# Two graph attention layers: picks of edges in three steps, elu as one maximum, and the residual add of twelve blocks on GpSimd

### Which function is being tuned?

```python
x = _layernorm(x + _L0_gnn_ref(x, adj, ...))          # first layer
# second layer: 16 heads of 32 columns
seq = (x @ W_seq).reshape(N, H, DH)
scores = leaky_relu(score1[:, :, None] + score2[:, None, :])
attn = softmax(scores + (1.0 - adj)[None] * MASK_VAL)
hidden = einsum('hij,jhd->ihd', attn, seq).reshape(N, D_IN)
hidden = hidden @ W_out + b_out
x = _layernorm(x + elu(hidden))
```

### What was edited?

`pick_edges` is cut into three steps which run in three successive blocks of the phase of keys, one block earlier to one block later than before; the picks of block 15 and those inside the sparse loop stay whole. The elu was `max(z, 0) + exp(min(z, 0))` in one instruction and `- 1 + x` in the next; it becomes `max(exp(min(z, 0)) - 1, z)` and a plain add. That add is done by GpSimd for blocks 0 to 11, each after the gathers of a block six further on (the last three after those of block 15). The spread of a block on ScalarE is taken one block later.

```diff
--- before.py
+++ after.py
@@ -606,6 +606,9 @@
                         g.indirect_dma_start(out=Grow[:, b % GR, k, :], out_offset=None, in_=seqtab,
                                              in_offset=bass.IndirectOffsetOnAxis(ap=source, axis=0)
                                              ).then_inc(landed, 16)
+                    for j in range(max(0, b - 6), b - 5 if b < NB - 1 else LAST):
+                        pool.wait_ge(z_sum, j + 1)
+                        g.tensor_tensor(x1[:, j, :], zt2[:, j % 2, :], x1[:, j, :], ALU.add).then_inc(z_used, 1)
 
         @block.tensor
         def _(pe):
@@ -1137,7 +1140,7 @@
 
                 act.wait_ge(z_made, b + 1)
                 if b >= 2:
-                    act.wait_ge(z_used, b - 1)
+                    act.wait_ge(z_sum, b - 1)
                 if measured > 0:
                     act.wait_ge(stat, 4 * measured)
                 s.activation(zt[:, b % 2, :], bank(6 + b % 2), ACT.Relu, scale=-1.0).then_inc(z_neg, 1)
@@ -1162,12 +1165,13 @@
             def spread_of(b):
 
                 act.wait_ge(z_used, b + 1)
-                s.activation(zt[:, b % 2, :], x1[:, b, :], ACT.Identity, accum_out=stats[:, b, 0:1]).then_inc(stat, 1)
+                act.wait_ge(z_exp, b + 2)
+                s.activation(zt[:, (b + 1) % 2, :], x1[:, b, :], ACT.Identity, accum_out=stats[:, b, 0:1]).then_inc(stat, 1)
                 act.wait_ge(stat, 4 * b + 1)
                 s.activation(mv[:, b, 0:1], stats[:, b, 0:1], ACT.Identity, scale=-1.0 / D).then_inc(stat, 1)
                 s.activation(stats[:, b, 1:2], stats[:, b, 0:1], ACT.Identity, scale=-float(D) ** -1.5).then_inc(stat, 1)
                 act.wait_ge(stat, 4 * b + 3)
-                s.activation(zt[:, b % 2, :], x1[:, b, :], ACT.Square, bias=stats[:, b, 1:2], scale=float(D) ** -0.5,
+                s.activation(zt[:, (b + 1) % 2, :], x1[:, b, :], ACT.Square, bias=stats[:, b, 1:2], scale=float(D) ** -0.5,
                              accum_out=mv[:, b, 1:2]).then_inc(stat, 1)
 
             def last_roots(lo, hi, k):
@@ -1231,20 +1235,21 @@
                         if b >= 2:
                             copy_turned(b - 2)
                         if b >= 4:
-                            elu_part(b - 4, b - 5)
-                        if b >= 5:
-                            spread_of(b - 5)
+                            elu_part(b - 4, b - 6)
+                        if b >= 6:
+                            spread_of(b - 6)
                         if b >= 2:
                             lay_bias(b - 2)
-                        if b >= 6 and b % 2 == 0:
-                            act.wait_ge(stat, 4 * (b - 4))
-                            last_roots(b - 6, b - 4, b // 2 - 3)
+                        if b >= 7 and b % 2 == 1:
+                            act.wait_ge(stat, 4 * (b - 5))
+                            last_roots(b - 7, b - 5, b // 2 - 3)
                         if b >= 7:
                             norm_of(b - 7)
-                    elu_part(LAST, LAST - 1)
-                    spread_of(LAST - 1)
+                    elu_part(LAST, LAST - 2)
+                    spread_of(LAST - 2)
                     copy_turned(NB - 2)
                     lay_bias(NB - 2)
+                    spread_of(LAST - 1)
                     act.wait_ge(stat, 4 * LAST)
                     last_roots(LAST - 2, LAST, LAST // 2 - 1)
                     norm_of(LAST - 3)
@@ -1818,18 +1823,22 @@
                                          ALU.max, ALU.min))
                     v.tensor_tensor(span[:, b % 2], span[:, b % 2], iota[:, 0:KE * P], ALU.is_equal).then_inc(span_made, 1)
 
-                def pick_edges(c, link):
-
-                    dve.wait_ge(keys_saved, 4 * c + 4)
+                def pick_edges(c, link, steps=(0, 1, 2)):
+
                     sp_ = kbuf[:, c % 2 * 4:c % 2 * 4 + 4].rearrange("p q k c -> p (q k) c")
-                    for q in range(4):
-                        ins = v.scalar_tensor_tensor(spot[:, 0, q * KE:(q + 1) * KE], rowid[:, 0:KE], 2.0,
-                                                     sp_[:, q * KE:(q + 1) * KE, 16], ALU.add, ALU.subtract)
-                    link(ins)
-                    link(v.tensor_tensor(pick[:, 0], kiota.unsqueeze(1).to_broadcast([P, 4 * KE, 16]),
-                                         spot[:, 0].unsqueeze(2).to_broadcast([P, 4 * KE, 16]), ALU.is_equal))
-                    link(v.tensor_tensor(pick[:, 1], pick[:, 0], sp_[:, :, 0:16], ALU.mult))
-                    link(v.tensor_reduce(spot[:, 1], pick[:, 1], X, ALU.add))
+                    if 0 in steps:
+                        dve.wait_ge(keys_saved, 4 * c + 4)
+                        for q in range(4):
+                            ins = v.scalar_tensor_tensor(spot[:, 0, q * KE:(q + 1) * KE], rowid[:, 0:KE], 2.0,
+                                                         sp_[:, q * KE:(q + 1) * KE, 16], ALU.add, ALU.subtract)
+                        link(ins)
+                        link(v.tensor_tensor(pick[:, 0], kiota.unsqueeze(1).to_broadcast([P, 4 * KE, 16]),
+                                             spot[:, 0].unsqueeze(2).to_broadcast([P, 4 * KE, 16]), ALU.is_equal))
+                    if 1 in steps:
+                        link(v.tensor_tensor(pick[:, 1], pick[:, 0], sp_[:, :, 0:16], ALU.mult))
+                        link(v.tensor_reduce(spot[:, 1], pick[:, 1], X, ALU.add))
+                    if 2 not in steps:
+                        return
                     v.tensor_scalar(eidx[:, c * 4 * KE:(c + 1) * 4 * KE], spot[:, 1], -1.0, 0.0, ALU.add, ALU.max)
                     lots = sp_.rearrange("p (q k) c -> p q k c", q=4)
                     v.tensor_tensor(s1e[:, 4 * c:4 * c + 4, H1:].rearrange("p q (k h) -> p q k h", k=KE),
@@ -1851,18 +1860,25 @@
                     make_key_span(b)
                     if b + 2 < NB:
                         sum_rows(b + 2)
-                    if b in (7, 11, 15):
-                        pick_edges(b // 4 - 1, link)
+                    if b in (6, 7, 8, 10, 11, 12):
+                        pick_edges(b // 4 - 1 if b % 4 else b // 4 - 2, link, ((b + 2) % 4,))
+                    if b == NB - 1:
+                        pick_edges(2, link)
                 for b in range(NB - 2, NB):
                     save_scores(b)
 
-                def add_elu(b, link=None):
+                def add_elu(b, link=None, by_pool=0):
 
                     dve.wait_ge(z_exp, b + 1)
-                    v.scalar_tensor_tensor(zt2[:, b % 2, :], bank(6 + b % 2), 0.0, ze[:, b % 2, :], ALU.max, ALU.add).then_inc(z_sum, 1)
+                    if b >= 2:
+                        dve.wait_ge(z_used, b - 1)
+                    v.scalar_tensor_tensor(zt2[:, b % 2, :], ze[:, b % 2, :], -1.0, bank(6 + b % 2), ALU.add, ALU.max).then_inc(z_sum, 1)
+                    if b < by_pool:
+                        return
                     dve.wait_ge(z_sum, b + 1)
-                    v.scalar_tensor_tensor(x1[:, b, :], zt2[:, b % 2, :], -1.0, x1[:, b, :], ALU.add,
-                                           ALU.add).then_inc(z_used, 1)
+                    if b == by_pool > 0:
+                        dve.wait_ge(z_used, b)
+                    v.tensor_tensor(x1[:, b, :], zt2[:, b % 2, :], x1[:, b, :], ALU.add).then_inc(z_used, 1)
                     if link:
                         dve.wait_ge(z_used, b + 1)
                         measure_rows(b, link)
@@ -1871,10 +1887,9 @@
 
                     b, cols = NB - 1, slice(c * D // 2, (c + 1) * D // 2)
                     dve.wait_ge(z_exp, NB + c)
-                    v.scalar_tensor_tensor(zt2[:, b % 2, cols], last_half(c), 0.0, ze[:, b % 2, cols], ALU.max, ALU.add).then_inc(z_sum, 1)
+                    v.scalar_tensor_tensor(zt2[:, b % 2, cols], ze[:, b % 2, cols], -1.0, last_half(c), ALU.add, ALU.max).then_inc(z_sum, 1)
                     dve.wait_ge(z_sum, NB + c)
-                    v.scalar_tensor_tensor(x1[:, b, cols], zt2[:, b % 2, cols], -1.0, x1[:, b, cols], ALU.add,
-                                           ALU.add).then_inc(z_used, 1)
+                    v.tensor_tensor(x1[:, b, cols], zt2[:, b % 2, cols], x1[:, b, cols], ALU.add).then_inc(z_used, 1)
                     dve.wait_ge(z_used, NB + c)
                     dve.wait_ge(var_made, NB + NB - 1 - LAST)
                     link(v.bn_stats(stats[:, b - c, :], x1[:, b, cols]))
@@ -2022,8 +2037,8 @@
                         if b in (2, 6, 10):
                             largest(b // 4 + 1)
                         if b >= 4:
-                            add_elu(b - 4)
-                    add_elu(LAST, late)
+                            add_elu(b - 4, None, LAST)
+                    add_elu(LAST, late, LAST)
                     finish(NB - 1)
                     add_elu(LAST + 1, late)
                     for b in (LAST, LAST + 1):
```

### Where does the old version spend its time?

One profiled execution on the slowest core, in us unless ns is written; L12 is line 12 of the kernel. 1 busy time (PEld: TensorE's weight loads), 2 busy tenths in 40 slices (PEclk: granted clock), 3 DMA queues, 4 the chain that ended last, 5 costly groups with the idle time before them and its releaser, 6 DMA issues.

```text
span 417.3 us, 5223 instructions
## 1 busy us (share of the span) xinstructions
PE 350.5 (84%) x1656; PEld 215.4 (52%) x1656; DVE 321.8 (77%) x816; ACT 200.2 (48%) x449; POOL 185.0 (44%) x178
## 2 busy tenths in 40 slices
PE   0989799779779998999999992559889999999970
PEld 0444554334334455478878781346555566566540
DVE  2999779844459666777786857688799999999762
ACT  3946577147063111355655432012246766757781
POOL 7765636755666010000000004776777878781000
PEclk9999899969989999999999998689999999999995
DMA  7999253333649550193111124765666667663113
GB/s 253 377 378 385 79 200 106 103 101 102 151 129 227 150 151 2 40 364 121 60 54 53 53 78 119 211 182 147 175 183 178 186 198 199 199 206 104 50 52 135
DMA packets 34757, 65.10 MB, mean 156 GB/s; under 512 B 15648, under 2 KB 16800, under 8 KB 32672
## 3 DMA queue, kind: packets, MB, share of 16 engines
q1 hardware_dynamic: 25632, 42.45, 30.4%
q0 software_dynamic: 9088, 22.20, 19.6%
HBM read 53.50 MB, written 8.52 MB: 149 GB/s over the span
## 4 chain that ended last, share of the span: by engine, by line
PE 37%; DVE 34%; ACT 6%; POOL 6%; another core or an unknown queue 5%; issue 5%; DMA 3%; SPq 0%; DVEq 0%; ACTq 0%; POOLq 0%
PE ps L638 17%; PE ps L840 12%; DVE adjT L1997 8%; POOL adjT L606 6%; DVE arenaB L1317 2%; DVE arenaC L1864 2%; DVE ps L1922 2%; DVE adjT L1862 2%; DVE ps L1915 2%; DVE arenaA L1928 2%; DMA stage<-in_adj_dram 2%; DVE stage L1987 2%; PE ps L829 1%; ACT adjT L1014 1%
## 5 line engine op out<-in xcount | busy, mean ns | idle before, releaser
L638 PE MATMUL ps<-arenaB,adjT 128*128 128x512 f16 x512 | 121.5, 392 | 14.5 <-ACT arenaC L1018 11.9
L529 POOL DMA_INDIRECT pr<-in_adj_dram,aidx x79 | 82.2, 1040 | 49.0 <-issue 21.8
L638 PEld LDWEIGHTS ps<-arenaB,adjT 128*128 128x128 f16 x512 | 50.2, 101 | 75.9 <-ACT adjT L1014 16.2
L606 POOL DMA_INDIRECT adjT<-seqtab,eidx x64 | 76.6, 1197 | 19.5 <-issue 19.5
L954 PE MATMUL ps<-adjT,stage 128*128 128x264 f32 x256 | 66.6, 407 | 20.3 <-DVE adjT L1997 12.9
L954 PEld LDWEIGHTS ps<-adjT,stage 128*128 128x128 f32 x256 | 48.9, 197 | 41.8 <-DVE ps L1922 14.8
L606 POOL DMA_INDIRECT adjT<-seqtab,near x16 | 20.4, 1273 | 112.2 <-DMA seqtab<-arenaA 105.6
L840 PE MATMUL ps<-stage 128*128 128x272 f32 x256 | 61.5, 394 | 0.1
L867 PE MATMUL ps<-adjT 128*128 128x512 f32 x120 | 54.1, 593 | 1.0 <-issue 1.0
L840 PEld LDWEIGHTS ps<-stage 128*128 128x128 f32 x256 | 47.4, 190 | 9.5 <-ACT stage L1103 0.8
L1997 DVE TENSOR_TENSOR adjT<-adjT 128x1024 f32<-128x1024 f32 (+2 forms) x35 | 47.8, 1370 | 1.9 <-issue 1.3
(11 more groups left out here) (277 smaller groups left out, 488.2 us busy)
## 6 DMA issues: line engine op xcount, KB each, us to landing
stage<-in_adj_dram SPq DMA_DIRECT2D x16, 1024.0 KB
seqtab<-arenaA SPq DMA_DIRECT2D x16, 264.0 KB, 2.0
arenaA<-in_x_dram SPq DMA_DIRECT2D x4, 1024.0 KB
out_dram<-arenaC SPq DMA_DIRECT2D x16, 256.0 KB
arenaB<-in_x_dram SPq DMA_DIRECT2D x1, 1536.0 KB, 10.6
pr<-in_adj_dram,aidx POOLq DMA_INDIRECT x79
arenaC<-in_L_gnn_Wq_dram SPq DMA_DIRECT2D x1, 1024.0 KB
arenaC<-in_L_gnn_Wk_dram SPq DMA_DIRECT2D x1, 1024.0 KB
```

Source lines behind the costliest of these rows:

```text
L529: g.indirect_dma_start(out=avals[:, t:t + 1], out_offset=None, in_=adj_flat, in_offset=bass.IndirectOffsetOnAxis(ap=aidx[:, t:t + 1], axis ...
L606: g.indirect_dma_start(out=Grow[:, b % GR, k, :], out_offset=None, in_=seqtab, in_offset=bass.IndirectOffsetOnAxis(ap=source, axis=0)).the ...
L638: ins = t.matmul(bank(4 + b % 2), adjT[:, b, j, :], xsplit[:, w, j, :], start=(j == 0 and w == 0), stop=(j == NB - 1 and w == 1))
```

### How long did it take before?

| | before |
|---|---|
| median of three runs | 415.71 us (414.31 to 417.72) |
| the profiled execution's own time | 419.0 us |
| its span | 417.3 us |
| TensorE busy | 350.5 us (84%) |
| VectorE busy | 321.8 us (77%) |
| ScalarE busy | 200.2 us (48%) |
| GpSimd busy | 185.0 us (44%) |

### What happened to the run time?

Slower: a run takes 2.6% more time than it did.

| | before | changed |
|---|---|---|
| median of ten runs | 416.05 us (414.23 to 420.39) | 429.08 us (423.49 to 431.09) |
| ratio to before | | 1.0257, 95% interval 1.0198 to 1.0316 |
| span of the profiled execution | 417.3 us | 426.7 us |
| VectorE busy | 321.8 us | 319.4 us |
| GpSimd busy | 185.0 us | 206.3 us |

A forecast was written before the change was run, and what follows sets the result against it. The prediction took VectorE to bound the sparse loop before and GpSimd after the change. Its terms, 6 - 2 + 0.5, made about 4.5 us slower: 420 us, range 408 to 427 us.

The forecast's parts named there:

- GpSimd would become the limit of the sparse loop: Sparse loop of the second layer: GpSimd replaces VectorE as limit, VectorE's savings turn into waits; last block about 6 us later.
- GpSimd has no time to give: Sparse loop: gathers follow one another with only 0.30 us of issue between, 8.1 us for a block of five.
- The size: Sparse loop: nine adds of 1.0 to 1.2 us, 10 us less 3.6 us slack, last block about 6 us later.
- the slack: Sparse loop: last gather, with an estimated 3 us to land, is 3.6 us early for VectorE's last block.
- The picks: Before the sparse phase: splitting saves TensorE's 0.86 us idle in each of two blocks, nearly 2 us.
- The maximum: Elu as one maximum: same number of passes, returns nothing.
- The end: Kernel's end: ScalarE has one more spread, near 1.8 us, partly hidden; counted as 0.5 us more.
- The way to the other side: Sparse loop: adds fall where VectorE blocks gathers anyway, GpSimd keeps 7.3 us per block, 409 us; faster by over 1%: 0.29.

### Why the direction was right and the size wrong

The main cause of the 13 us is the adds in GpSimd's queue, in front of the gathers. Nine blocks of the sparse loop took 72.1 us before and 84.05 us with the change; with the adds alone put back on VectorE they took 72.73 us.

That an add costs so much there, and not only that it has a length, is shown by a pair of kernels. With twelve spare adds of the same shape on GpSimd, which no engine waited for, and the real adds on VectorE, the kernel took 427.67 us. With fills of equal length (1.33 us, an add takes 1.28) that read nothing, at the same places, it took 416.37 us, against 415.92 us before. GpSimd's adds read their operands from SBUF, and where one of them met a pass of VectorE that has both operands in SBUF, one of the two was held until the other had ended: VectorE's product over 1536 columns, 1.75 us alone, took 3.02 us. The gathers in the same queue are held by such passes as well.

How this works in the changed kernel itself is in part argued. In three of the nine blocks an add met this product, and they took 8.96 us each. In the other six none did, and they took 9.53 us each: there the gathers stood 2.0 to 2.4 us per block in waits for VectorE's passes (1.5 to 1.9 us before), the add took its full 1.28 us behind them, and VectorE waited 2.2 to 2.4 us for the gathers of all but one. That the collisions of the first three blocks bring this order about is not shown.

The Trainium skill, "SBUF — State Buffer", section "Who interferes with whom", says that a VectorE instruction with two SBUF inputs contends with a GpSimd instruction that reads SBUF, "not with one that only writes it". The traces agree: a product of 1.75 us took 3.02 us over an add of 1.28 us and stayed at 1.75 us over a fill. The same section reports `tensor_tensor` as not stalling DMAs that GpSimd issues. Here the indirect gathers, which usually take 0.95 us, took 2.06 us when they began inside such a product, already before the change; for these gathers the measurement decides. They take their indices from a table in SBUF; whether that is the reason no run shows.

Point by point:

- That GpSimd would become the limit of the sparse loop was right. Its share of the chain rose from 6% to 26%, and VectorE waits 2.3 us per block for gathers late in the loop, as forecast.
- That GpSimd has no time to give, as its gathers follow one another without a gap, is the step that failed. The prediction took the 8.1 us per block between gathers as the queue's own length, and simply added the adds to it. About 1.7 us of it (8.0 us less five gathers of 0.95 us with 0.30 us of issue each) were waits for VectorE's passes, and they can give way: with the spare fills a block took 8.20 us from one start of VectorE to the next, against 8.08 us without them. With the adds they did not: a block of 8.1 us and 1.44 us of add make 9.5 us, and the last six blocks took 9.53 us. So the addition held in the changed kernel, but not for the reason given, and that the direction came out right is partly luck. The prediction had seen a gather held by a product and named that as contention, but did not ask whether the add would be held, or hold VectorE, in the same way.
- The size: nine adds were put at 10 us less 3.6 us of slack, about 6 us. Block 15 began 12.3 us later, counted from the first gather. From first to last gather it is 16.1 us more, of which 13.0 us are the nine adds (1.28 us each, the first 2.72 us as it waited for a product; 1.0 to 1.2 us was estimated) and 4.6 us longer gathers, less 1.5 us of idle time; the slack swallowed 3.8 us, close to the 3.6 us forecast. (The 3 us for the last gather's rows to land were estimated; after the change VectorE starts 2.8 us after that gather's end.)
- The picks were put at nearly 2 us and gave 2.7 us: the phase of keys went from 68.97 to 66.24 us. The prediction counted only TensorE's 0.86 us of idle time in the block of the picks; that block took 5.44 us and the one behind it 4.77 us where 4.42 us is usual, so each of the two picks cost 1.37 us. The kernel with only the split picks and the maximum took 413.44 us, a ratio of 0.9964 with an interval of 0.9924 to 1.0003, which alone would not show a gain. The maximum gives nothing, as foreseen: nine blocks took 72.08 us with it and 72.1 us before.
- The end was put at 0.5 us more and is 2.4 us longer, 27.8 instead of 25.4 us; it was 27.8 to 28.4 us in all five other kernels with the spread taken a block later, and 25.4 us in the one without. ScalarE has one more spread and one more pair of roots to do there, and little hides them: VectorE's pass of the elu for block 13 waits 4.09 us for ScalarE's exponential, and waited 2.16 us before. Timeline of VectorE before:

```profile
399.47 0.69 DVE L1862 SCALAR_TENSOR_TENSOR adjT<-ps,adjT 128x512 f32<-128x512 f32 x1 [2.16 <-ACT adjT L1145]
```

and after:

```profile
403.57 0.23 DVE L1941 RECIPROCAL sden<-ps 128x16 f32<-128x16 f32 x1
403.83 0.69 DVE L1943 TENSOR_TENSOR arenaA<-ps,sden 128x512 f32<-128x512 f32 x1
408.61 0.69 DVE L1875 SCALAR_TENSOR_TENSOR adjT<-adjT,ps 128x512 f32<-128x512 f32 x1 [4.09 <-ACT adjT L1148]
```

- The terms as measured: 12.3 - 2.7 + 2.4 = 12.0 us, near the 13.0 us between the medians, where the forecast had 6 - 2 + 0.5 = 4.5 us. With 420 us forecast, 429.08 us lies 2 us above the range of 408 to 427 us.
- The way to the other side, adds that fall where a gather would have been blocked anyway, is what the spare fills did. The adds did not: where they fell into a product, one of the two was held.

What stays open is how much of the changed kernel's loss comes from the adds' own collisions and how much from the order in which gathers and passes meet. With fills in place of the changed kernel's adds, and the same waits, seven blocks took 7.1 to 8.7 us and the last two 9.8 and 9.3 us, with no add on GpSimd; two other executions of that kernel took 425 and 428 us and have no profile.

### What carries over to other kernels?

Before work moves to GpSimd, look at which of VectorE's passes have both operands in SBUF, and whether the moved instruction reads SBUF: if so, its time can come on top of VectorE's passes instead of off them, as in the product of 3.02 us. A queue without gaps isn't yet full: compare its usual instruction (0.95 us) with its mean (1.2 us) to see how much of it is waiting. Work moved later in a loop can be paid for at the loop's end, if the engine that does it is waited for there: here with 2.4 us.

### What did the runs show that was not expected?

- The holding is nearly exact: a product of 1536 columns took 1.75 us alone, 2.60 to 2.74 us over an add of 0.87 us, and 3.01 to 3.14 us over one of 1.28 us. When an add began inside a product that was under way, it could also be the add that was held: one took 2.72 us beside a product of 1.75 us.
- Only passes with both operands in SBUF held gathers. Before the change, a gather at 335.08 us began inside VectorE's pass of the elu, which has one operand in PSUM and 0.37 us to go, and took its usual 0.95 us; one at 345.59 us, inside a pass with both operands in SBUF and 0.45 us to go, took 1.27 us.
- GpSimd's add over 512 columns takes 1.28 us and over 320 columns 0.87 us, so 2.1 ns per column; its fill of 1450 columns takes 1.33 us, 0.9 ns per column at most.
- The block's length is not a smooth function of GpSimd's work: with the same fills in the same kernel it was 7.1 us in one block and 9.8 us in another, by where the gathers met VectorE's passes. The loop's time can't be had by adding lengths alone.
